# A transformer block on one core: half tiles for the first batch, other banks and another order around the tenth expert tile, and a final normalisation split between ScalarE and VectorE

## The diff under test

The first batch's input is loaded, normalised and transposed in two tiles of 128 tokens with signals of their own; its first head's products are ordered by the part they need. The first four heads' projections go to four different banks. VectorE, instead of GpSimd, makes the low parts of the third and fourth head's weights. The statistics of the other three batches' input move from heads 1, 2, 3 to heads 5, 10, 12. The gate products of the first four expert tiles have four banks, and the down products move to banks 2 and 5. The ninth down product and some products that nobody reads (`keep_busy`) stand ahead of the tenth tile's transposes, and the eleventh tile's transposes behind the tenth tile's gate products. At the end TensorE sums both arrays for three of the four batches; ScalarE subtracts only the mean, and VectorE multiplies by the reciprocal deviation and adds `x` in one operation. The diff, cut to its core:

```diff
-        ps_qk = bank[0:2]
+        ps_qk = [bank[0], bank[1], bank[7], bank[6]] + [bank[n % 2] for n in range(4, SLOTS)]
...
-        ps_gu = [bank[2], bank[3], bank[5]] + [bank[2 + (i + 1) % 2] for i in range(3, TILE_MAX)]
-        ps_y = bank[4:6]
+        ps_gu = [bank[2], bank[3], bank[5], bank[4]] + [bank[3 + i % 2] for i in range(4, TILE_MAX)]
+        ps_y = [bank[2], bank[5]]
...
-        DVE_HEADS, DVE_PAIRS = 2, 1
+        DVE_HEADS, DVE_PAIRS = 4, 1
+
+        X_SLOTS = (5, 10, 12)
...
+            sp.dma_start(x[:, 0, :], x_rows[:, 0, :]).then_inc(dma_first_x[0], 16)
...
-            power("x", 0)
-            low_qk(2)
+            for s in range(2):
+                pool.wait_ge(dve_first_var[s], 1)
+                pool.tensor_tensor(first_rstd[:, s:s + 1], first_eps[:, s:s + 1], minus_half[:, 0:1], ALU.pow).then_inc(pool_first_rstd[s], 1)
+                pool.wait_ge(pool_first_rstd[s], 1)
+                pool.wait_ge(dve_first_mean[s], 1)
+                pool.tensor_tensor(first_shift[:, s:s + 1], first_mean[:, s:s + 1], first_rstd[:, s:s + 1], ALU.mult).then_inc(pool_first_shift[s], 1)
             pool.wait_ge(dma_rope, 32)
             times_sine(0)
             times_sine(1)
-            low_qk(3)
+            low_qk(4)
...
-                power("moe", u)
+                root("moe", u)
...
+            sc.dma_start(x[:, 1, :], x_rows[:, 1, :]).then_inc(dma_first_x[1], 16)
...
-            normalise("x", 0, xn, x)
+            def first_norm(s):
+
+                sc.wait_ge(pool_first_shift[s], 1)
+                sc.activation(xn[:, s, :], x[:, s, :], ACT.Identity, bias=first_shift[:, s:s + 1],
+                              scale=first_rstd[:, s:s + 1]).then_inc(act_first_norm[s], 1)
+
+            first_norm(0)
+            first_norm(1)
             high_qk(0)
-            sc.wait_ge(pe_xT, 1)
-            copy(xT_h[:, 0, :, :], ps_s[:, :].rearrange("p (k t) -> p k t", k=KM)).then_inc(act_xT, 1)
+            sc.wait_ge(pe_first_xT[1], 1)
+            copy(xT_h[:, 0, :, P:T], ps_first[1][:, 0:KM * P].rearrange("p (k t) -> p k t", k=KM)).then_inc(act_first_xT, 1)
             high_qk(1)
             high_v(0)
             high_qk(2)
             swap(0)
             high_qk(3)
             swap(1)
...
             xgT_out(EARLY)
+            weigh(8, experts[8])
             for i in range(EARLY, TILE_MAX + 2):
                 if i + 1 < TILE_MAX:
                     experts[i + 1] = place_gu(i + 1)
                     xgT_out(i + 1)
                 if i < TILE_MAX:
                     gelu(i)
-                if i > EARLY:
+                if i > EARLY + 1:
...
-            def scale_result(u):
+            def centre(u):
 
                 n = NORMS.index(("moe", u))
-                sc.wait_ge(pool_shift, n + 1)
+                sc.wait_ge(dve_mean, n + 1)
                 sc.wait_ge(pe_sum, u + 1)
-                sc.wait_ge(dve_two, u + 1)
+                if u == 0:
+                    sc.wait_ge(dve_two, 1)
                 for i in range(2):
                     sc.activation(sum_b[:, 2 * u + i, :], ps_sum[u][:, i * M:(i + 1) * M], ACT.Identity,
-                                  bias=shift[:, 2 * n + i:2 * n + i + 1],
-                                  scale=rstd[:, 2 * n + i:2 * n + i + 1]).then_inc(act_moe, 1)
+                                  bias=minus_mean[:, 2 * n + i:2 * n + i + 1]).then_inc(act_moe, 1)
 
             for u in range(4):
-                scale_result(u)
+                centre(u)
...
+            def first_stats(s):
+
+                dve.wait_ge(dma_first_x[s], 16)
+                chain(dve.bn_stats(stats[:, s, :], x[:, s, :]))
+                chain(dve.bn_aggr(mean_var[:, s, :], stats[:, s, :]))
+                dve.tensor_scalar(first_eps[:, s:s + 1], mean_var[:, s, 1:2], EPS, None, ALU.add).then_inc(dve_first_var[s], 1)
+                dve.tensor_scalar(first_mean[:, s:s + 1], mean_var[:, s, 0:1], -1.0, None, ALU.mult).then_inc(dve_first_mean[s], 1)
+
+            def first_xT_high():
+
+                dve.wait_ge(pe_first_xT[0], 1)
+                dve.tensor_copy(xT_h[:, 0, :, 0:P], ps_first[0][:, 0:KM * P].rearrange("p (k t) -> p k t", k=KM)).then_inc(dve_first_xT, 1)
+
+            def first_xT_low(s):
+
+                dve.wait_ge(act_first_xT if s else dve_first_xT, 1)
+                cols = slice(s * P, (s + 1) * P)
+                m = dve.tensor_tensor(xT_l[:, 0, :, cols], ps_first[s][:, 0:KM * P].rearrange("p (k t) -> p k t", k=KM),
+                                      xT_h[:, 0, :, cols].bitcast(F32), ALU.subtract)
+                if s == 1:
+                    m.then_inc(dve_xT, 1)
+
+            first_stats(0)
+            first_stats(1)
+            first_xT_high()
+            first_xT_low(0)
             low_qk(0)
-            xT_low(0, ps_s)
+            first_xT_low(1)
             low_qk(1)
             low_v(0)
+            low_qk(2)
...
-            def add_x(u):
-
+            def moe_stats(u):
+
+                dve.wait_ge(pe_sum, u + 1)
+                row_stats(ps_sum[u][:, :].rearrange("p (s m) -> p s m", s=2), "moe", u, 0)
+
+            def finish(u):
+
+                n = NORMS.index(("moe", u))
+                dve.wait_ge(pool_rstd, n + 1)
                 if u < B - 1:
                     dve.wait_ge(pool_x, 2 * u + 2)
                 else:
                     dve.wait_ge(act_x, 1)
                 for i in range(2):
                     dve.wait_ge(act_moe, 2 * u + i + 1)
-                    dve.tensor_tensor(sum_b[:, 2 * u + i, :], sum_b[:, 2 * u + i, :], x[:, 2 * u + i, :], ALU.add).then_inc(dve_out, 1)
-
-            def moe_stats(u):
-
-                dve.wait_ge(pe_sum, u + 1)
-                row_stats(ps_sum[u][:, :].rearrange("p (s m) -> p s m", s=2), "moe", u, 0)
-
-            for u in range(4):
-                add_two(u)
+                    dve.scalar_tensor_tensor(out=sum_b[:, 2 * u + i, :], in0=sum_b[:, 2 * u + i, :],
+                                             scalar=rstd[:, 2 * n + i:2 * n + i + 1], in1=x[:, 2 * u + i, :],
+                                             op0=ALU.mult, op1=ALU.add).then_inc(dve_out, 1)
+
+            add_two(0)
             moe_stats(0)
             moe_stats(1)
             moe_stats(2)
-            add_x(0)
+            finish(0)
             moe_stats(3)
-            for u in range(1, 4):
-                add_x(u)
+            finish(1)
+            finish(2)
+            finish(3)
...
-                if n >= 2:
-                    pe.wait_ge(dve_rope, n - 1)
+                if n >= 4:
+                    pe.wait_ge(dve_rope, n - 3 if n < 6 else n - 1)
                 for w in range(2):
-                    m = product(ps_qk[n % 2][:, w * T:(w + 1) * T],
+                    m = product(ps_qk[n][:, w * T:(w + 1) * T],
...
+            def first_chunk():
+
+                pe.wait_ge(act_qk, 1)
+                pe.wait_ge(dve_first_xT, 1)
+                pe.wait_ge(act_first_xT, 1)
+                for w in range(2):
+                    for k in range(KM):
+                        pe.matmul(ps_qk[0][:, w * T:(w + 1) * T], qk_h[:, 0, w, k, :], xT_h[:, 0, k, :],
+                                  start=(w == 0 and k == 0), stop=False, skip_group_check=True)
+                qk_split(pe, 0)
+                for w in range(2):
+                    for k in range(KM):
+                        pe.matmul(ps_qk[0][:, w * T:(w + 1) * T], qk_l[:, 0, w, k, :], xT_h[:, 0, k, :],
+                                  start=False, stop=False, skip_group_check=True)
+                pe.wait_ge(dve_xT, 1)
+                for w in range(2):
+                    for k in range(KM):
+                        m = pe.matmul(ps_qk[0][:, w * T:(w + 1) * T], qk_h[:, 0, w, k, :], xT_l[:, 0, k, :],
+                                      start=False, stop=(k == KM - 1), skip_group_check=True)
                 m.then_inc(pe_qk, 1)
...
-                    elif i >= 3:
+                    elif i >= 4:
...
-            keep_busy(qkT[:, 0, 0, 0:P], qkT[:, 0, :, :].rearrange("p w t -> p (w t)"), 4)
+            keep_busy(qkT[:, 0, 0, 0:P], qkT[:, 0, :, :].rearrange("p w t -> p (w t)"), 2)
+            keep_busy(qkT[:, 0, 0, 0:P], qkT[:, 0, 0, :], 1)
             pe.wait_ge(dma_ident, 16)
-            pe.wait_ge(act_norm, 1)
-            turn_rows(0, ps_s).then_inc(pe_xT, 1)
-            qk_chunk(0)
+            for s in range(2):
+                pe.wait_ge(act_first_norm[s], 1)
+                for k in range(KM):
+                    m = pe.transpose(ps_first[s][:, k * P:(k + 1) * P], xn[:, s, k * P:(k + 1) * P], ident[:, :])
+                m.then_inc(pe_first_xT[s], 1)
+                keep_busy(qkT[:, 0, 0, 0:P], qkT[:, 0, 0, 0:P], 2 - s)
+            first_chunk()
...
             pe.wait_ge(dve_table, 1)
+            keep_busy(ident[:, :], ones[:, :], 5, bank[6])
+            down(8)
             turn_tile(EARLY)
-            for i in range(EARLY, TILE_MAX + 2):
```

(93 more changed lines are left out.)

9 lines of the change are left out of this document (4 added, 5 removed).

## The program it belongs to

```python
def _layernorm(x, axis=-1, eps=1e-05):
    m = jnp.mean(x, axis=axis, keepdims=True)
    v = jnp.var(x, axis=axis, keepdims=True)
    return (x - m) / jnp.sqrt(v + eps)

# attention: x (4, 256, 256), wq, wk, wv (256, 16, 128), wo (16, 128, 256)
q = rope(jnp.einsum('bim,mhd->bhid', x, wq))
k = rope(jnp.einsum('bim,mhd->bhid', x, wk))
v = jnp.einsum('bim,mhd->bhid', x, wv)
s = jnp.einsum('bhid,bhjd->bhij', q * mult, k * mult) - INFTY_APPROX * mask   # causal
p = jax.nn.softmax(s, axis=-1)
r = jnp.einsum('bhid,hdm->bim', jnp.einsum('bhij,bhjd->bhid', p, v), wo)

# experts: gate_up_proj (16, 256, 512), down_proj (16, 256, 256)
logits = x @ router_weight.T + router_bias
top_val, top_idx = jax.lax.top_k(logits, 4)
router_scores = zeros.at[..., top_idx].set(softmax(top_val))
gate_up = jnp.einsum('th,ehd->etd', x, gate_up_proj) + gate_up_proj_bias[:, None, :]
gate, up = jnp.minimum(gate_up[..., ::2], 7.0), jnp.clip(gate_up[..., 1::2], -7.0, 7.0)
glu = gate * jax.nn.sigmoid(gate * 1.702)
out = jnp.einsum('etd,edh->eth', (up + 1.0) * glu, down_proj) + down_proj_bias[:, None, :]
out = (out * router_scores.T[:, :, None]).sum(axis=0)

# the block
x = x + _layernorm(attention(_layernorm(x)))
x = x + _layernorm(experts(_layernorm(x)))
```

## The kernel as it stood

| | before |
|---|---|
| median of 3 runs | 492.46 us |
| the profiled execution's own time | 493.98 us |
| its span in the trace | 491.9 us |
| TensorE products (PE) busy | 466.0 us, 95% |
| VectorE (DVE) busy | 362.3 us, 74% |
| ScalarE (ACT) busy | 325.3 us, 66% |
| GpSimd (POOL) busy | 248.3 us, 50% |

### One profiled run, no edit

How to read it: one execution, slowest core, us unless ns; L and a number is a source line. 1 busy time by engine, 2 the same in 40 slices (tenths; PEclk the granted TensorE clock), 3 DMA queues, 4 the chain that set the end, 5 groups by cost and what they waited for, 6 DMA issues and landing times. The chain is left out here.

```text
span 491.9 us, 11694 instructions
## 1 busy us (share of the span) xinstructions
PE 466.0 (95%) x3466; PEld 435.9 (89%) x3466; DVE 362.3 (74%) x1267; ACT 325.3 (66%) x809; POOL 248.3 (50%) x234
## 2 busy tenths in 40 slices
PE   7799999999999999999999999999889999999991
PEld 4698898999999999999999998888679999999980
DVE  3798798777786678687578699667747688867746
ACT  4878986777667677567667656668436556665613
POOL 2888785436232246535354236313875555756513
PEclk9999999999999999999999999999989999999997
DMA  8367751999400000000265535550285656665462
GB/s 253 110 197 232 232 172 45 346 370 369 155 1 1 23 14 37 25 25 27 85 223 193 194 129 186 189 154 25 86 172 102 104 93 105 118 116 74 52 184 86
DMA packets 61660, 65.25 MB, mean 133 GB/s; under 512 B 4960, under 2 KB 56480, under 8 KB 61600
## 3 DMA queue, kind: packets, MB, share of 16 engines
q1 hardware_dynamic: 53008, 53.44, 34.3%
q0 software_dynamic: 7872, 10.49, 12.3%
q10 hardware_dynamic: 720, 0.59, 0.4%
HBM read 31.58 MB, written 32.92 MB: 131 GB/s over the span
## 5 line engine op out<-in xcount | busy, mean ns | idle before, releaser
L530 POOL TENSOR_TENSOR by_sin<-by_sin,rope_sin 128x512 f32<-128x512 f32 x64 | 82.8, 1293 | 140.3 <-ACT by_sin L671 133.2
L1381 PE MATMUL bank<-xT_parts,qk_h 128*128 128x256 f32 x512 | 99.6, 292 | 3.6 <-DVE xT_parts L973 1.5
L671 ACT ACTIVATE by_sin<-bank 64x512 f32<-64x512 f32 x128 | 75.8, 593 | 31.9 <-PE bank L1381 30.1
L1582 PE MATMUL bank<-xgT,gu_now 128*128 128x128 f32 x752 | 93.7, 278 | 0.8 <-DVE up L1186 0.7
L628 POOL DMA_INDIRECT sum_d<-y,xg x44 | 70.0, 1590 | 43.9 <-ACT y L799 25.5
L1582 PEld LDWEIGHTS bank<-xgT,gu_now 128*128 128x128 f32 x752 | 89.2, 194 | 2.2 <-issue 2.0
L1381 PEld LDWEIGHTS bank<-xT_parts,qk_h 128*128 128x128 f32 x512 | 79.1, 191 | 4.7 <-issue 2.6
L693 ACT ACTIVATE prob<-score,row_bias 128x128 f32<-128x128 f32 (+1 forms) x128 | 57.0, 448 | 27.3 <-DVE row_bias L998 24.7
L1381 PE MATMUL bank<-xT_parts,qk_l 128*128 128x256 f32 x256 | 72.4, 283 | 0.0
L1381 PE MATMUL bank<-wv_h,xT_parts 128*128 128x256 f32 x256 | 66.6, 324 | 1.4 <-ACT V L671 1.4
L988 DVE TENSOR_TENSOR qkT<-bank,by_sin 128x512 f32<-128x512 f32 x64 | 44.2, 691 | 17.5 <-POOL by_sin L530 15.0
(11 more groups left out here) (183 smaller groups left out, 1061.4 us busy)
## 6 DMA issues: line engine op xcount, KB each, us to landing
rows_d<-blank SPq DMA_DIRECT2D x32, 576.0 KB, 7.3
gu_w<-_L_ffn_gate_up_proj_dram SPq DMA_DIRECT2D x16, 512.0 KB
xg<-rows_d SPq DMA_DIRECT2D x47, 144.0 KB, 2.4
dn_w<-in_L_ffn_down_proj_dram SPq DMA_DIRECT2D x16, 256.0 KB
raw_qk<-in_L_attn_wq_dram SPq DMA_DIRECT2D x16, 128.0 KB, 3.6
raw_qk<-in_L_attn_wk_dram SPq DMA_DIRECT2D x16, 128.0 KB, 3.6
raw_v<-in_L_attn_wv_dram SPq DMA_DIRECT2D x8, 256.0 KB, 2.8
raw_o<-in_L_attn_wo_dram SPq DMA_DIRECT2D x16, 128.0 KB, 2.8
```

The lines of the kernel that those rows point to most:

```text
L530: pool.tensor_tensor(v, v, rope_sin[:, :].unsqueeze(1).broadcast_to([P, 2, T]), ALU.mult).then_inc(pool_sin, 1)
L671: return sc.activation(out, in_, ACT.Copy)
L1381: m = pe.matmul(out, lhs, rhs, start=first and i == 0, stop=last and i == len(terms) - 1, skip_group_check=not (first and last))
L1582: m = pe.matmul(ps_gu[i][:, (2 * s + r) * P:(2 * s + r + 1) * P], gu_now[:, i % 2, k, s, r * P:(r + 1) * P], xgT[:, i % XT, k, :], start=( ...
```

## Forecast, written ahead of the run

The prediction took TensorE to bound the kernel, its idle time at the start, tenth tile and end counting fully: 4.1 + 2.6 + 1.8 = 8.5 us, and 492.5 - 8.5 = 484.0 us, range 481.4 to 487.4.

## On the chip

New time over old: 0.9913, so faster.

The changed kernel took 489.21 us (median of 6 runs, 488.77 to 489.6), the kernel before 492.88 us beside it (6 runs, 491.75 to 494.75). The ratio is 0.9913, with a 95% interval of 0.9892 to 0.9934. The gain is 3.7 us; 8.5 were forecast, and the range of 481.4 to 487.4 does not hold the time.

What follows compares the result with a forecast made beforehand.

Steps and rivals of the forecast that it cites:

- the start, forecast at 4.1 us: Kernel start: first head's products end 1.7 us earlier, later waits save 2.3, part of a bank wait goes; 4.1 us in all.
- one stream of products: Long middle of the kernel: TensorE runs products without a break, so its idle time at the edges counts fully.
- The first half: Kernel start: half tiles, with rounded products ahead of the low parts, end the first head's products 1.7 us earlier.
- The second half: Kernel start: four banks and low weight parts on VectorE remove most of the 1.41 and 0.96 us waits; 2.3 us.
- The tenth tile's mechanism: Tenth tile: down product and fillers fill the gap, no wait for the eleventh tile's rows; 2.6 us gained.
- a new bubble: Around the tenth tile: TensorE idles for the eleventh tile's transposes, costing about 0.8 us.
- the earlier start: Tenth tile: its products start about 1.2 us earlier, no longer waiting for the eleventh tile.
- The end's term of 1.8 us: Kernel end, last statistics to last add: 0.7 us from fewer adds, 1.1 from centring beside the power; 1.8 us.
- Its first part: Kernel end: three adds fewer ahead of the last statistics, but six more sums on TensorE, gain 0.7 us.
- The second, ScalarE centring while GpSimd takes the power: Kernel end: centring runs beside the power instead of after it, gaining 1.1 us.
- The way to a slower kernel: First products and end: shorter fillers lower TensorE's clock, extra sums delay the last statistics; 493.5 us, chance of slower 0.02.

## Looking back

### Why the prediction was wrong

**The main cause of the measured gain is the tenth tile, then the end.** The kernel got faster by 3.7 us (ratio 0.9913, 0.9892 to 0.9934). With the whole start as before, and only the expert tiles' banks, the order around the tenth tile and the end changed, it took 0.9921 of the time before (490.10 against 494.14 us), all of the gain within what can be measured. With the tenth tile's old order put back alone, it took 0.9959: this place is worth 1.9 to 2.3 us by time. With the old end put back alone it took 0.9928, which makes the end 0.4 to 0.7 us, not separated from zero. The two are 2.3 to 3.0 us together. No run put the banks of the first expert tiles back; in the trace a wait of 0.75 us for VectorE is gone there, and 0.39 us of lead are left of it ahead of the tenth tile.

**The step that failed is the start, forecast at 4.1 us.** It said that the first products would come 1.7 us earlier, that two waits of TensorE (1.41 us for a low weight part, 0.96 us for normalised probabilities) would mostly go, and that all of it counts since the middle is one stream of products. The first half came and was more: the first head's products ended 2.1 us earlier (at 9.55 instead of 11.67), and the third head's, whose wait of 0.67 us on a bank was gone, were 2.55 us ahead. The second half was not: the two waits made place for one of 1.59 us for the first rotated head and one of 1.75 us for the probabilities, and by the third slot (a slot is one head of one batch in attention) the lead was 0.02 us. Another execution of the same kernel had 3.39 us at the third head and 0.92 at the third slot, so 2.5 us were lost in both. The start put back, with the moved statistics and everything else as changed, gave 489.31 us beside 489.61: half tiles, four banks and the moved low parts are worth nothing that the time shows. The premise of one stream of products held only later: from the thirteenth slot to the 58th the lead stayed within 0.05 us of 1.5. In the old order of the tenth tile it failed once more: with that order put back, TensorE came to the first gate products 1.03 us late and still began the tenth tile's at 359.63 us (359.60 before), since these wait for the eleventh tile's rows.

**What paces the first slots is not TensorE.** VectorE is busy for 9.80 of the 10 us from 20 to 30 us in the changed kernel's trace, TensorE for 7.78; in the kernel before it was 9.68 and 7.82, so this could be read ahead of the change. That VectorE sets the pace there is read from these shares and from the waits; no run took work off it in these slots. The forecast took TensorE's waits as things to be removed one by one. When the cause of the 1.59 us wait was removed by itself (two queues reordered, so that a weight load landing at 13.85 us held neither ScalarE nor VectorE), the lead was 1.51 us at the third slot and 0.18 at the fourth, and the time 489.65 us. Part of VectorE's load is not in its own work, before as after (the pair named here took 1.66 us in the kernel before): the two operations that normalise the first probabilities took 1.54 us while GpSimd ran beside them from 20.90 to 22.16, and the same pair took 0.55 us at 28.76, with GpSimd idle. In the kernel before, a pair that began at 24.52 took 0.55 us too, though a GpSimd operation began beside it at 24.86.

```profile
20.97 1.54 DVE L1041 TENSOR_SCALAR prob<-prob,row_rec 128x128 f32<-128x128 f32 x2
...
28.76 0.55 DVE L1041 TENSOR_SCALAR prob<-prob,row_rec 128x128 f32<-128x128 f32 x2
```

The Trainium skill, page "SBUF — State Buffer", section "SBUF: two separate sides", says that VectorE in its two-port modes and GpSimd take turns at one pair of ports, each for a whole instruction. The trace agrees: the longer pair lasts until just behind the end of the GpSimd operation that had begun before it.

**A part of the change that was not given a term carried some of the trace's lead.** The statistics of the other three batches' input moved from slots 2 to 4 to later ones. With the old start and the statistics moved, the lead grew from -0.32 us at the third slot to 1.49 at the ninth; with the statistics left in place it was -0.01 there. At the thirteenth slot 1.16 and 0.72 us were left. In time this is 0.8 us at most (0.9905 against 0.9921, not separated). On the new start, putting them back cost nothing: 488.52 us, ratio 0.9893. The 0.72 us stand in a trace whose start is the old one in every line, so of the lead that the changed kernel's trace has there (1.52) only some 0.8 us can come from its start.

**The tenth tile's mechanism was right, its size 2.2 us for 2.6.** From the last down products ahead of it to the last down product of all, the lead grew from 1.52 to 3.74 us. The forecast let the products start 1.2 us earlier, save 1.3 by the clock, leave a down product of 0.9 behind and lose 0.8 to a new bubble. The sixteen gate products began 2.39 us earlier, 0.87 beyond the lead that came in. They took 2.02 us and not 3.26, which gave 1.24: in the old order they followed 3.9 us of waits, and the granted clock was 0.50, the lower level, for most of them. The down product gave 0.87 and the bubble took 0.84. The mis-sized term is the earlier start. Without the eight unread products, and with the new order kept, the kernel took 490.92 us beside 489.61, with a lower mean clock in eight of ten executions; so by the medians the fillers hold 1.3 of some 2.2 us and the order the rest, with intervals that overlap (0.992 to 0.9977 and 0.9895 to 0.9948). In the one trace without them the clock held, so that the gain of the fillers lies at this place is not shown.

**The end's term of 1.8 us was 1.27.** Its first part, fewer adds of VectorE ahead of the last statistics, was right (0.74 us between the last down product and the last statistics, 0.7 forecast). The second, ScalarE centring while GpSimd takes the power, gave 0.53 and not 1.1: the power no longer has the shift and ScalarE's operation behind it, but six multiply-and-adds of 0.4 us now stand in one row of VectorE's queue (2.46 us) where the old end had its adds done while it waited.

**The terms were sized on one execution of the kernel before.** Its traced execution was 1.1 us slower than its median, so 5.0 us between the traces are 3.7 between the medians. The tenth tile and the end as traced, 2.22 + 1.27 us, are 3.5 without any start.

**The way to a slower kernel was seen, but in the wrong place.** The forecast named two: that the shorter fillers let TensorE's clock fall in the first products, and that the extra sums delay the last statistics. The statistics came 0.74 us earlier after the last down product. The first products ran at 1.00 in every trace; the fall came later, from about 24 to 27 us, after the waits for the first scores and the first probabilities, in four of six traces with the changed start. The granted clock was 0.50 from 25 to 27 us in all four, the lower level of 1.2 GHz. What it cost is open: the kernel with the statistics put back had the fall in its trace, and with 1.65 us at the thirteenth slot the largest lead of all. The Trainium skill, page "TensorE: Matmul & The Clock Gate", section "What's actually happening", says that the gate's phase is not tied to the kernel, so that one kernel is at the low clock for different stretches from run to run. That agrees with the same idle time here (0.8 us busy of 2 from 20 to 22 us) ahead of a fall in one trace and ahead of none in another.

### What to carry to other kernels

Time won at the head of a pipeline is kept only as far as the engine that it was won for also sets the pace of the next stages; before a head start is added to the sum, look at the busy share of the others in the slots behind it. A wait that a reordering removes has to be followed to the next operand that comes late. Idle time just ahead of a long run of products can cost twice, by itself and by the clock (sixteen products took 3.26 us in the old order, 2.02 in the new), and unread products in it are worth trying; judge them by the median of many executions, since a single trace may show the fall or not. A lead read against one trace of the kernel before carries that execution's own losses, here 0.72 us.

### What the runs showed of the hardware

The same instructions with the same waits ran at a granted clock of 1.00 in two traces (20 to 34 us of the changed kernel) and fell to 0.50 for about 3 us in four others. In the rows stand the window, its length and the busy time of PE, PEld, VectorE, ScalarE and GpSimd, then the granted clock, the share of the DMA engines and GB/s:

```profile
20.00:22.00 2.00, 0.83 (x7) 0.62 (x6) 1.97 (x8) 1.91 (x7) 1.95 (x2) 1.00 0.02 5
22.00:24.00 2.00, 1.37 (x8) 1.09 (x9) 1.97 (x6) 1.19 (x3) 1.68 (x3) 1.00 0.41 135
24.00:26.00 2.00, 2.00 (x10) 1.81 (x9) 2.00 (x4) 1.94 (x4) 1.92 (x4) 0.53 0.18 52
```

These are the windows of the changed kernel without the unread products at the tenth tile. The changed kernel's, with the same start, in an execution without the fall:

```profile
20.00:22.00 2.00, 0.82 (x7) 0.61 (x6) 1.97 (x8) 1.92 (x7) 1.95 (x2) 1.00 0.03 2
22.00:24.00 2.00, 1.38 (x8) 1.09 (x9) 1.97 (x6) 1.18 (x3) 1.69 (x3) 1.00 0.41 129
24.00:26.00 2.00, 1.83 (x14) 1.57 (x13) 2.00 (x4) 1.93 (x4) 1.93 (x4) 1.00 0.19 53
```

The two are alike to 0.02 us up to 24 us; only the clock then differs, and with it the products done (10 against 14 in 2 us). The kernel before spread more over its executions than the changed one: 490.29 to 496.51 us over 31 runs with mean clocks of 0.985 to 0.994, against 488.53 to 490.25 over 10 with 0.992 to 0.998. The mean clock takes in stretches in which TensorE has no products: with the old end alone put back it was 0.988 to 0.993 in seven executions, and in the trace of one of them it fell to 0.50 behind the last product.
